# DMA transposes in place of TensorE transposes for the normalised input of a fused macaron layer

## The chip, the cores and the metric

The kernel runs on the 8 cores of one Trainium2 chip. Every core runs the same program on its own 2 of the 16 sequences; the cores exchange nothing. The metric is the device time of one execution in microseconds, taken on the slowest core. The two runs shown of the kernel before took 3048.14 and 3431.18 us (median 3239.66).

## The reference

Input x is (16, 2048, 1024) in float32. The layer is a feed-forward block (FFN), an attention block and the same FFN again, each on a layer-normalised input and each added to the residual stream.

```python
def ffn(x, w_gate, w_up, w_down):             # hidden size 3072, int32 weights, scale 1/127
    wg, wu, wd = (w.astype(x.dtype) / 127 for w in (w_gate, w_up, w_down))
    gate = einsum('bsd,hd->bsh', x, wg)
    up   = einsum('bsd,hd->bsh', x, wu)
    return einsum('bsh,dh->bsd', silu(gate) * up, wd)

def attn(x, ln_g, ln_b, Wq, bq, Wk, bk, Wv, bv):   # 16 heads of 64, not causal
    xn = layernorm(x) * ln_g + ln_b
    q, k, v = xn @ Wq + bq, xn @ Wk + bk, xn @ Wv + bv    # split in heads
    w = softmax(q k^T / 8)
    return w v

x = x + 0.5 * ffn(layernorm(x), ...)
x = x + attn(layernorm(x), ...)
x = x + 0.5 * ffn(layernorm(x), ...)
```

## The kernel before, in words

**Units.** The work of a core is cut into 23 units that run in a fixed order: for sequence 0 the first FFN (one unit of 1024 rows, which also converts the integer weights and stores them as bf16, and two of 512 rows), then four QKV units of 512 rows; then the first FFN of sequence 1 in four units, beside which the attention of sequence 0 runs; four QKV units of sequence 1; the second FFN of sequence 0 in four units, beside which the attention of sequence 1 runs; and the second FFN of sequence 1 in four units with nothing beside them. Units with attention beside them are called shared (`u.shared`).

**Ticks.** A unit is a list of ticks (`Unit.ticks`): phase, index i, and step k. An FFN unit of 512 rows has 24 gate and up steps i ("gu") of 16 ticks, one matmul each, and 8 down steps i ("dn") of 24 ticks, two matmuls each. A QKV unit has 24 steps i of 8 ticks: 16 for q and k, 8 for v. Each engine walks the same list and emits what it has to do at a tick: `ffn_pe`, `ffn_dve`, `ffn_sp` and so on. That is the only planner: the place of an instruction in an engine's program is the (i, k) at which it is emitted, and what it waits for is written beside it as semaphore waits. An engine executes in its program's order, so whatever stands behind a waiting instruction waits too. This holds for SP as well, which issues nearly all loads, and all its DMAs go out on one queue.

**The input of a unit.** Rows are handled in tiles of 128 rows: 8 for the first unit, 4 for each of the other 22. The tiles of the next unit (`nx`) are prepared inside the current one: SP loads a tile (`x_load`, 128x1024 float32 into one of four buffers `xb`), VectorE computes mean and variance (`ln_stats`), GpSimd the reciprocal root (`ln_rstd`), VectorE writes the normalised tile in bf16 into one of two buffers `xntm` (`ln_norm`), TensorE transposes it in eight 128x128 pieces into a PSUM bank of psF (`transposes`, line 402), and VectorE copies the bank to the feature-major input `xnf` or `xnfB` (`evacuate`: one copy for an FFN unit, line 417; for a QKV unit eight instructions that also apply ln_g and ln_b, line 422). `ln_norm` of a tile waits until the tile two before it has been transposed. In a down phase this happens at i = 1 to 4, in a QKV unit at i = 5, 9, 13 and 17.

**Weights.** Gate and up weights come in slabs of 512 KB each into two slots of `wgs` and `wus` (line 676). Down weights come in quarters of 1536 KB into two slots of `wds` (`load_quarter`, line 704): the load of quarter c is emitted at dn i = 2(c-1), k = 1, waits until the down steps of quarter c-2 are done, that is until step i = 2(c-1) begins, and TensorE needs the quarter at i = 2c. The residual `rb` has four slots; its load for step i+2 (line 716) is emitted at step i and waits until the store of step i-2 has landed. In a QKV unit, the projection weights of pair c of q and k steps are loaded at i = 2(c-3) (line 884) and are needed at i = 2c.

Of the kernel before, what the change touches and what calls it, by code (L numbers as in the profile page):

```python
# [166 lines left out]
def build_program():  # L167
# [66 lines left out]
    xntm = at("xntm", 16384, 2 * 1024, BF16)  # L234
# [42 lines left out]
    s_rs = sem("s_rs")  # L277
    s_xn = sem("s_xn")
    s_tp = sem("s_tp")
    s_ev = sem("s_ev")  # L280

    d_wg = sems("d_wg", 2)
# [92 lines left out]
    def ln_rstd(e, t):  # L375
# [4 lines left out]
        e.tensor_tensor(rsb[:, c:c + 1], veb[:, c:c + 1], half[:, 0:1],  # L380
                        op=ALU.pow).then_inc(s_rs, 1)

    def ln_norm(e, t):
        c = t % 4
        if t >= 2:
            e.wait_ge(s_tp, t - 1)
        e.wait_ge(s_rs, t + 1)
        e.tensor_scalar(out=xntm[:, (t % 2) * 1024:(t % 2 + 1) * 1024],
                        in0=xb[:, c * 1024:(c + 1) * 1024],
                        scalar1=mvb[:, c * 2:c * 2 + 1], scalar2=rsb[:, c:c + 1],  # L390
                        op0=ALU.subtract, op1=ALU.mult).then_inc(s_xn, 1)
# [18 lines left out]
        return xnfB if u.kind == "Q" and u.g % 2 == 1 else xnf  # L410

    def evacuate(e, t):
        u, l = TILES[t]
        x = input_of(u)
        e.wait_ge(s_tp, t + 1)
        if u.kind == "F":
            e.tensor_copy(
                x[:].rearrange("p (a t) -> p a t", a=8)[:, :, l * 128:(l + 1) * 128],
                tp_bank(t).rearrange("p (a t) -> p a t", a=8)).then_inc(s_ev, 1)
            return  # L420
        for dc in range(8):
            inst = e.tensor_scalar(
                out=x[:, dc * 512 + l * 128: dc * 512 + (l + 1) * 128],
                in0=tp_bank(t)[:, dc * 128:(dc + 1) * 128],
                scalar1=gch[:, dc:dc + 1], scalar2=bch[:, dc:dc + 1],
                op0=ALU.mult, op1=ALU.add)
        inst.then_inc(s_ev, 1)
# [22 lines left out]
    def ffn_pe(e, u, pv, nx):  # L450
        G, nb = u.G, 1 if u.shared else 2
        x, h = (xnf10, hsb10) if u.from_int else (xnf, hsb)
        after_shared = pv is not None and pv.shared
        for what, i, k in u.ticks():
            if what == "pro":
                if k == 6 and 1 <= i <= 4:
                    transposes(e, u.t0 + i - 1)
            elif what == "gu":
                j = u.j0 + i
                hc, th = u.piece(i)  # L460
                J = u.J0 + hc // 2
                sl = J % 2
                if k == 0:
                    if hc % 2 == 0 and th == 0:
                        if u.from_int:
                            e.wait_ge(s_cv[0], J + 1)
                            e.wait_ge(s_cv[1], J + 1)
                        else:
                            e.wait_ge(d_wg[sl], 16 * ((J - 12) // 2 + 1))
                            e.wait_ge(d_wu[sl], 16 * ((J - 12) // 2 + 1))  # L470
                    if hc == 0:
                        e.wait_ge(s_ev, u.t0 + 4 * (th + 1))
                    if j >= nb:
                        e.wait_ge(s_gc, j - nb + 1)
                    if i == 0 and after_shared:
                        if u.shared:
                            e.wait_ge(s_do, u.R0 - 1)
                        else:
                            e.wait_ge(s_exp, 1024)
                if k == 8:  # L480
                    if j >= nb:
                        e.wait_ge(s_h, j - nb + 1)
                    if i == 0 and after_shared and u.shared:
                        e.wait_ge(s_do, u.R0)
                w, out = (wgs, gate_bank(u, j)) if k < 8 else (wus, up_bank(u, j))
                dc = k % 8
                o = sl * 2048 + dc * 256 + (hc % 2) * 128
                inst = e.matmul(out, w[:, o:o + 128],  # L488
                                x[:, dc * G + th * 512: dc * G + (th + 1) * 512],
                                start=(dc == 0), stop=(dc == 7))  # L490
                if k == 7:
                    inst.then_inc(s_g, 1)
                if k == 15:
                    inst.then_inc(s_u, 1)
                if u.from_int and i == 1 and k in (3, 9, 15):
                    transposes(e, u.t0 + 4 + k // 6)
                    if k == 15:
                        transposes(e, u.t0 + 7)
                if u.chain:
                    bound_pe(e, 1 - u.s, i, k)  # L500
            elif what == "dn":
                oq, tp = i // u.tp, i % u.tp
                R = u.R0 + i
                Q = u.Q0 + oq
                if k == 0:
                    if tp == 0:
                        if u.from_int:
                            e.wait_ge(s_cv[2], 3 * (Q + 1))
                        else:
                            e.wait_ge(d_wd[Q % 2], 16 * ((Q - 4) // 2 + 1))  # L510
                    if i == 0:
                        e.wait_ge(s_gc, u.j0 + u.nu)
                        e.wait_ge(s_h, u.j0 + u.nu - u.nth)
                        if after_shared and not u.shared:
                            e.wait_ge(s_y, 128)
                    if R >= 2:
                        e.wait_ge(s_do, R - 1)
                    if u.shared and nx is not None and 0 <= i - 2 < nx.nl:
                        e.wait_ge(s_ev, nx.t0 + i - 1)
                if k == 12 and nx is not None and 1 <= i <= nx.nl:  # L520
                    if u.shared:
                        e.wait_ge(s_do, R)
                    elif i == 1 and after_shared:
                        e.wait_ge(s_do, u.R0)
                    transposes(e, nx.t0 + i - 1)
                a = k // 12
                out = down_bank(u, R)[:, a * 256:(a + 1) * 256]
                for hc in (2 * (k % 12), 2 * (k % 12) + 1):
                    if i == 0 and a == 0 and hc == 23:
                        e.wait_ge(s_h, u.j0 + u.nu)  # L530
                    o = hc * G + tp * 256 + a * 128
                    inst = e.matmul(out, h[:, o:o + 128],  # L532
                                    wds[:, (Q % 2) * 6144 + hc * 256:
                                        (Q % 2) * 6144 + (hc + 1) * 256],
                                    start=(hc == 0), stop=(hc == 23))
                if k == 23:
                    inst.then_inc(s_dn, 1)
            yield
# [18 lines left out]
    def ffn_dve(e, u, pv, nx):  # L557
# [53 lines left out]
        for what, i, k in u.ticks():  # L611
# [38 lines left out]
            elif what == "dn":  # L650
# [7 lines left out]
                    if 2 * u.tp <= i < 2 * u.tp + 3:  # L658
                        convert_dn(9 + i - 2 * u.tp)
                if nx is not None:  # L660
                    if k == 3 and 1 <= i <= nx.nl:
                        ln_norm(e, nx.t0 + i - 1)
                    if k == 4 and i < nx.nl:
                        ln_stats(e, nx.t0 + i)
                    if k == 18 and 1 <= i <= nx.nl:
                        if nx.kind == "Q" and nx.g == 0 and i == 1:
                            e.wait_ge(d_cst, 64)
                        evacuate(e, nx.t0 + i - 1)
                if k == 23 and i == u.nd - 1:
                    residual(i)  # L670
            yield
# [7 lines left out]
    def ffn_sp(e, u, pv, nx):  # L679
# [59 lines left out]
        for what, i, k in u.ticks():  # L739
# [41 lines left out]
            elif what == "dn":  # L781
# [8 lines left out]
                if nx is not None and nx.kind == "Q" and i == 0 and k == 2:  # L790
# [2 lines left out]
                    e.wait_ge(s_u, u.j0 + u.nu)  # L793
                    for c in range(4):
                        projection_load(e, nx, c)
                if nx is not None and k == 5 and 1 <= i <= nx.nl:
                    x_load(e, nx.t0 + i + 3)
            yield

    def ffn_pool(e, u, pv, nx):  # L800
# [85 lines left out]
    def qkv_pe(e, u, pv, nx):  # L886
# [18 lines left out]
        for what, i, k in u.ticks():  # L905
            if what == "qk":
                n = 16 * g + i
                P = 8 * (4 * s + g) + i // 2
                if k == 0:
                    if i == 0:  # L910
                        e.wait_ge(s_ev, u.t0 + 4)
                        if g == 0:
                            after(e, s_exp, 512 * s)
                    if i % 2 == 0:
# [10 lines left out]
            else:  # L925
# [12 lines left out]
                if k == 7:  # L938
# [3 lines left out]
                    if g == 3 and iv == 7:  # L942
# [2 lines left out]
                        e.transpose(nbank[0:16, 256:384], nrun[:, 0:16], identf[:])  # L945
                        e.transpose(nbank[0:16, 384:512], nrun[:, 16:32], identf[:]
                                    ).then_inc(s_np, 1)
            if nx is not None and k == 0 and i >= 5 and i % 4 == 1 and (i - 5) // 4 < 4:
                if i == 5 and g == 0:
                    e.wait_ge(s_do, pv.R0 + pv.nd)  # L950
                transposes(e, nx.t0 + (i - 5) // 4)
            yield

    def qkv_act(e, u, pv, nx):
# [22 lines left out]
    def qkv_dve(e, u, pv, nx):  # L977
# [46 lines left out]
        for what, i, k in u.ticks():  # L1024
# [6 lines left out]
            if nx is not None:  # L1031
# [2 lines left out]
                    ln_stats(e, nx.t0 + l)  # L1034
                if k == 2 and i % 4 == 3 and l < 4:
                    ln_norm(e, nx.t0 + l)
                if k == 1 and i >= 6 and i % 4 == 2 and l - 1 < 4:
                    evacuate(e, nx.t0 + l - 1)
            if k == 7 and i == 23:
                value(7)  # L1040
            yield
# [1 line left out]
    def qkv_sp(e, u, pv, nx):  # L1043
        s, g = u.s, u.g
        for what, i, k in u.ticks():
# [15 lines left out]
            if k == 3 and 1 <= i <= 8:  # L1061
# [3 lines left out]
                e.dma_start(qs[s].ap()[i - 1][:, g * 512:(g + 1) * 512],  # L1065
                            stg[:, sl * 512:(sl + 1) * 512]).then_inc(d_qs[sl], 16)
            if nx is not None and k == 4 and i % 4 == 3 and (i - 3) // 4 < 4:
                x_load(e, nx.t0 + (i - 3) // 4 + 4)
            if i == 17 and k == 1 and nx.kind == "F":
                e.wait_ge(s_qk, 64 * (s + 1))  # L1070
# [328 lines left out]
```

## Time and profile before

| | |
|---|---|
| profiled execution, us | 3052.02 |
| span of the slowest core (core 0), us | 3050.4 |
| spans of the 8 cores, us | 3037.6 to 3050.4 |
| granted TensorE clock, share of full speed | 0.996 to 0.999 |
| TensorE matmul busy | 2985.9 us, 98% |
| VectorE, ScalarE, GpSimd busy | 37%, 46%, 10% |
| DMA, mean over the span | 178 GB/s; 544.40 MB in 168343 packets |
| share of the 16 DMA engines' time | SP's queue 46.3%, GpSimd's 7.1% |

By stages of core 0, worked out from the times at which units begin: the first sequence's FFN from 23 to 566 us, its QKV to 746, the first shared stage to about 1575, QKV of sequence 1 to about 1655 and beyond it to 1755, the second shared stage to about 2530, and the last four FFN units to the end.

How to read it: busy time is the union of an engine's instructions. A matmul of 512 columns has a duration of 379 ns in the records, and successive ones start 216 ns apart, so what an instruction costs TensorE is read from the starts of its neighbours and not from its duration. A wait row says how long an engine stood idle and which event ended it.

### The profile page before, as it was taken

The page shows a single profiled execution, that of the slowest core. Times are in us where ns is not written, and L with a number is a line of the kernel's source. Part 1 is how long each engine was busy: PE and PEld are TensorE (multiplying, and loading weights), DVE is VectorE, ACT ScalarE, POOL GpSimd, SP SyncE. Part 2 cuts the span into 40 slices and gives each one's busy share as a digit, 9 for nine tenths or more (in the row PEclk, how much of TensorE's full clock was granted, in tenths as well). Part 3 has the DMA queues.
Part 4 walks back from the last instruction along what each step waited for, and adds up shares of the span by engine and source line. Part 5 has one row for each costly group of instructions (what it writes and reads, how often), then busy time and mean ns, then how long its engine had stood idle before and what let it go on. Part 6 is the DMA issues. An engine that isn't in the chain of part 4 may idle for free.

```text
span 3050.4 us, 67320 instructions; the slowest of 8 cores (3037.6 to 3050.4 us)
## 1 busy us (share of the span) xinstructions
PE 2985.9 (98%) x25354; PEld 1676.9 (55%) x25354; DVE 1143.3 (37%) x2112; ACT 1391.5 (46%) x1539; POOL 318.0 (10%) x560
## 2 busy tenths in 40 slices
PE   6999899999999999999999999999999999999999
PEld 3467365644465474564555446547456465747556
DVE  5442122565343433424446543342443431313311
ACT  1110101121777867777732277786777772010110
POOL 1111010100011010010110001101011010101000
PEclk9999999999999999999999999999999999999999
DMA  8967778655345254363466534434436344646554
GB/s 273 308 230 232 193 245 249 224 180 178 107 160 179 101 185 148 116 214 112 158 200 194 177 110 156 168 133 156 146 131 213 109 157 174 235 166 215 178 175 159
DMA packets 168343, 544.40 MB, mean 178 GB/s; under 512 B 18272, under 2 KB 67424, under 8 KB 156256
## 3 DMA queue, kind: packets, MB, share of 16 engines
q1 hardware_dynamic: 146272, 464.59, 46.3%
q0 software_dynamic: 21760, 75.51, 7.1%
q8 instruction: 214, 3.51, 0.5%
q14 instruction: 97, 0.79, 0.1%
HBM read 462.44 MB, written 83.89 MB: 179 GB/s over the span
## 4 chain that ended last, share of the span: by engine, by line
PE 88%; DMA 6%; DVE 2%; issue 2%; ACT 1%; SPq 0%; POOL 0%; DVEq 0%; ACTq 0%; POOLq 0%
PE psF L488 20%; PE psS L488 18%; PE psF L532 11%; PE psV L532 10%; PE psV L1193 9%; PE psS L1176 8%; PE psS L919 7%; DMA wus<-wuT 2%; PE psS L934 2%; PE psV L934 2%; DMA wint<-L_ffn_w_up 2%; PE psF L402 1%; ACT eb L1214 1%; DMA wds<-wdT 1%; DVE hsb L578 0%
## 5 line engine op out<-in xcount | busy, mean ns | idle before, releaser
L1214 ACT ACTIVATE eb<-psS,cb 128x1024 bf16<-128x1024 f32 x1024 | 1083.5, 1110 | 365.1 <-PE psS L1176 365.1
L550 ACT ACTIVATE thb<-psS 128x512 f32<-128x512 f32 x192 | 114.6, 597 | 834.8 <-PE psS L488 827.8
L1193 PEld LDWEIGHTS psV<-Vs,eb 128*128 128x128 bf16 x8192 | 341.3, 97 | 268.3 <-issue 187.7
L488 PE MATMUL psF<-xnf,wus 128*128 128x512 bf16 x1536 | 411.4, 379 | 5.1 <-DVE hsb L578 4.7
L488 PE MATMUL psF<-xnf,wgs 128*128 128x512 bf16 x1536 | 411.0, 379 | 1.1 <-DVE gsb L627 0.7
L1193 PE MATMUL psV<-Vs,eb 128*128 128x65 bf16 x8192 | 409.8, 193 | 0.0
L532 PE MATMUL psF<-wds,hsb 128*128 128x256 bf16 x3072 | 396.8, 273 | 0.0
L488 PE MATMUL psS<-xnf,wgs 128*128 128x512 bf16 x1536 | 368.8, 383 | 17.3 <-DMA wus<-wuT 12.8
L488 PE MATMUL psS<-xnf,wus 128*128 128x512 bf16 x1536 | 363.5, 379 | 1.8 <-DVE hsb L578 1.8
L532 PE MATMUL psV<-wds,hsb 128*128 128x256 bf16 x3072 | 344.3, 274 | 4.9 <-DMA wds<-wdT 4.9
L532 PEld LDWEIGHTS psV<-wds,hsb 128*128 128x128 bf16 x3072 | 300.9, 98 | 43.1 <-issue 5.7
L578 DVE TENSOR_TENSOR hsb<-psS,thb 128x512 bf16<-128x512 f32 x192 | 132.4, 691 | 497.9 <-PE psS L488 494.9
L1176 PE MATMUL psS<-qst,kst 64*128 64x512 bf16 x2048 | 311.5, 381 | 4.2 <-ACT eb L1214 4.2
L532 PEld LDWEIGHTS psF<-wds,hsb 128*128 128x128 bf16 x3072 | 275.6, 98 | 35.5 <-issue 8.5
L570 DVE SCALAR_TENSOR_TENSOR thb<-thb,gsb 128x512 f32<-128x512 f32 x192 | 135.7, 707 | 359.1 <-ACT thb L553 359.1
L488 PEld LDWEIGHTS psS<-xnf,wgs 128*128 128x128 bf16 x1536 | 150.6, 99 | 202.7 <-issue 28.9
L488 PEld LDWEIGHTS psS<-xnf,wus 128*128 128x128 bf16 x1536 | 150.4, 98 | 184.4 <-issue 5.2
L627 DVE COPY gsb<-psF 128x512 f32<-128x512 f32 x192 | 132.5, 690 | 178.8 <-PE psF L488 178.5
L488 PEld LDWEIGHTS psF<-xnf,wus 128*128 128x128 bf16 x1536 | 129.0, 98 | 123.3 <-issue 25.7
L1243 POOL TENSOR_TENSOR xacc<-xacc,ytm 128x256 f32<-128x256 f32 x128 | 91.0, 728 | 970.9 <-DVE ytm L1229 951.1
L488 PEld LDWEIGHTS psF<-xnf,wgs 128*128 128x128 bf16 x1536 | 129.7, 98 | 111.8 <-issue 13.2
L1176 PEld LDWEIGHTS psS<-qst,kst 64*128 64x128 bf16 x2048 | 59.3, 94 | 187.2 <-issue 187.1
(89 smaller groups left out, 1903.7 us busy)
## 6 DMA issues: line engine op xcount, KB each, us to landing
wgs<-wgT SPq DMA_DIRECT2D x168, 512.0 KB, 3.7
wus<-wuT SPq DMA_DIRECT2D x168, 512.0 KB, 4.8
wds<-wdT SPq DMA_DIRECT2D x56, 1536.0 KB, 8.1
xb<-L_attn_x SPq DMA_DIRECT2D x32, 512.0 KB, 6.4
rb<-L_attn_x SPq DMA_DIRECT2D x64, 256.0 KB, 7.1
x1s<-rb POOLq DMA_DIRECT2D x64, 256.0 KB, 6.2
xb<-x1s SPq DMA_DIRECT2D x32, 512.0 KB, 6.2
wgs<-w SPq DMA_DIRECT2D x32, 512.0 KB, 5.5
```

The source lines that it names most:

```text
L488: inst = e.matmul(out, w[:, o:o + 128], x[:, dc * G + th * 512: dc * G + (th + 1) * 512], start=(dc == 0), stop=(dc == 7))
L532: inst = e.matmul(out, h[:, o:o + 128], wds[:, (Q % 2) * 6144 + hc * 256: (Q % 2) * 6144 + (hc + 1) * 256], start=(hc == 0), stop=(hc == 23))
L550: e.activation(th, gate_bank(u, j), AF.Silu, scale=QS).then_inc(s_gc, 1)
L570: e.scalar_tensor_tensor(out=t, in0=t, scalar=1.0, in1=gsb[:, sl * 512:(sl + 1) * 512], op0=ALU.add, op1=ALU.mult).then_inc(s_t, 1)
L578: e.tensor_mul(out, up_bank(u, j), t).then_inc(s_h, 1)
L627: e.tensor_copy(gsb[:, (j % 2) * 512:(j % 2 + 1) * 512], gate_bank(u, j)).then_inc(s_gc, 1)
L919: inst = e.matmul(qk_bank(n), w_slot(P)[:, o:o + 128], x[:, k * 512:(k + 1) * 512], start=(k == 0), stop=(k == 7))
L934: inst = e.matmul(v_bank(n), x[:, k * 512 + ti * 128: k * 512 + (ti + 1) * 128], wds[:, ov * 4096 + k * 512: ov * 4096 + (k + 1) * 512], s ...
L1176: inst = e.matmul(bank(psS, 2 * (i % 2) + par), kst[64 * par:64 * par + 64, hp * 2048 + r * 128: hp * 2048 + (r + 1) * 128], qst[64 * par: ...
L1193: inst = e.matmul(bank(psV, par)[:, qt * 65:(qt + 1) * 65], eb[:, (i % NE) * 1024 + par * 512 + qt * 128: (i % NE) * 1024 + par * 512 + (q ...
L1214: e.activation(eb[:, (i % NE) * 1024:(i % NE + 1) * 1024], psS[:, (i % 2) * 1024:(i % 2 + 1) * 1024], AF.Exp, bias=cb8[:, hp:hp + 1], scal ...
L1243: e.tensor_tensor(x, x, y.rearrange("p (q c) -> p q c", q=4), op=ALU.add).then_inc(s_xa, 1)
```

## The change

The first unit's 8 tiles stay as they were. For the 88 tiles of the other 22 units, the TensorE transposes, the psF banks they went through, and the VectorE evacuations are gone. Instead SP issues one DMA transpose per tile from `xntm` (128x1024 bf16, 256 KB) to the tile's columns in `xnf` or `xnfB`; each destination row is eight runs of 128 elements, 256 bytes. Its completion semaphores (`d_t`, four in turn) take the place of the evacuation's where TensorE starts a unit, and of the transposes' where `ln_norm` reuses an `xntm` buffer, so VectorE now waits for a DMA there. For a QKV unit, ln_g and ln_b are applied in place by eight VectorE instructions of 128x512 (`gains`) once all four tiles have landed, at dn i = 7, k = 3 or at QKV i = 20, k = 1.

In a down phase the transposes are emitted on SP at (i, k) = (1, 8), (3, 10), (3, 16) and (5, 12), the fourth tile's `ln_norm` and the last `x_load` move from i = 4 to i = 5. In a QKV unit they are emitted at i = 3, 7, 11, 15, k = 4.

```diff
+    def await_tile(e, t):
+        e.wait_ge(d_t[t % 4], 16 * ((t - 8) // 4 + 1))
     def ln_norm(e, t):
         c = t % 4
-        if t >= 2:
+        if t >= 10:
+            await_tile(e, t - 2)
+        elif t >= 2:
             e.wait_ge(s_tp, t - 1)
...
+    def transpose(e, t):
+        u, l = TILES[t]
+        e.wait_ge(s_xn, t + 1)
+        e.dma_start_transpose(
+            input_of(u)[:].rearrange("p (a t) -> p a t", a=8)[:, :, l * 128:(l + 1) * 128],
+            xntm[:, (t % 2) * 1024:(t % 2 + 1) * 1024]).then_inc(d_t[t % 4], 16)
+    def gains(e, u):
         x = input_of(u)
+        for l in range(4):
+            await_tile(e, u.t0 + l)
         for dc in range(8):
             inst = e.tensor_scalar(
-                out=x[:, dc * 512 + l * 128: dc * 512 + (l + 1) * 128],
-                in0=tp_bank(t)[:, dc * 128:(dc + 1) * 128],
+                out=x[:, dc * 512:(dc + 1) * 512], in0=x[:, dc * 512:(dc + 1) * 512],
...
@@ ffn_pe, gate and up @@
-                    if hc == 0:
-                        e.wait_ge(s_ev, u.t0 + 4 * (th + 1))
+                    if hc == 0 and u.from_int:
+                        e.wait_ge(s_ev, 4 * (th + 1))
+                    elif hc == 0:
+                        for l in range(4):
+                            await_tile(e, u.t0 + l)
@@ ffn_pe, down @@
-                    if u.shared and nx is not None and 0 <= i - 2 < nx.nl:
-                        e.wait_ge(s_ev, nx.t0 + i - 1)
-                if k == 12 and nx is not None and 1 <= i <= nx.nl:
-                    if u.shared:
-                        e.wait_ge(s_do, R)
-                    elif i == 1 and after_shared:
-                        e.wait_ge(s_do, u.R0)
-                    transposes(e, nx.t0 + i - 1)
@@ ffn_dve, down @@
-                    if k == 3 and 1 <= i <= nx.nl:
-                        ln_norm(e, nx.t0 + i - 1)
+                    if k == 3 and i in (1, 2, 3, 5):
+                        ln_norm(e, nx.t0 + min(i, 4) - 1)
...
+                    if nx.kind == "Q" and k == 3 and i == 7:
+                        e.wait_ge(d_cst, 64)
+                        gains(e, nx)
@@ ffn_sp, down @@
-                if nx is not None and k == 5 and 1 <= i <= nx.nl:
-                    x_load(e, nx.t0 + i + 3)
+                if nx is not None and k == 5 and i in (1, 2, 3, 5):
+                    x_load(e, nx.t0 + min(i, 4) + 3)
+                if nx is not None and (i, k) in ((1, 8), (3, 10), (3, 16), (5, 12)):
+                    if i == 1:
+                        e.wait_ge(s_u, u.j0 + u.nu)
+                    transpose(e, nx.t0 + (i - 1) // 2 + (1 if i == 5 or k == 16 else 0))
@@ qkv_pe @@
-            if nx is not None and k == 0 and i >= 5 and i % 4 == 1 and (i - 5) // 4 < 4:
-                if i == 5 and g == 0:
-                    e.wait_ge(s_do, pv.R0 + pv.nd)
-                transposes(e, nx.t0 + (i - 5) // 4)
@@ qkv_sp @@
             if nx is not None and k == 4 and i % 4 == 3 and (i - 3) // 4 < 4:
+                if i == 3 and g == 0:
+                    e.wait_ge(s_dn, pv.R0 + pv.nd)
+                elif i == 3:
+                    e.wait_ge(s_v, 32 * s + 8 * g)
+                transpose(e, nx.t0 + (i - 3) // 4)
                 x_load(e, nx.t0 + (i - 3) // 4 + 4)
```

**TensorE, down phase of a unit without attention.** The first fence is the program before (psV is the down accumulator, wds the down weights, hsb the hidden activations), the second the changed one.

```order
L532 MATMUL psV<-wds,hsb 128x256 x72
L402 MATMUL psF<-ident,xntm 128x128 x8
L532 MATMUL psV<-wds,hsb 128x256 x48
L402 MATMUL psF<-ident,xntm 128x128 x8
L532 MATMUL psV<-wds,hsb 128x256 x48
```

```order
L543 MATMUL psV<-wds,hsb 128x256 x384
```

Four groups of eight transposes are gone from between the 384 down matmuls, and nothing has come in their place.

**SP, down phase of the second of the last four units.** The changed program, from the residual loads of steps i = 2 and 3 on (rb residual, xb the next unit's rows, wds a quarter of the down weights); the bracket is what the instruction waits for.

```order
L362 DMA xb_43<-x2s1 128x1024 [waits s_xn,d_xo0,d_xo1,d_xo2,d_xo3]
L430 DMA_TRANSPOSE xnf_51<-xntm_44 128x8x128 [waits s_u,s_xn]
L714 DMA wds_50<-wdT 128x6144 [waits s_dn]
L726 DMA rb_45<-x2s1 128x2x256 [waits d_ro0]
L362 DMA xb_43<-x2s1 128x1024 [waits s_xn,d_xo0,d_xo1,d_xo2,d_xo3]
L726 DMA rb_45<-x2s1 128x2x256 [waits d_ro1]
L362 DMA xb_43<-x2s1 128x1024 [waits s_xn,d_xo0,d_xo1,d_xo2,d_xo3]
L430 DMA_TRANSPOSE xnf_51<-xntm_44 128x8x128 [waits s_xn] x2
L714 DMA wds_50<-wdT 128x6144 [waits s_dn]
L726 DMA rb_45<-x2s1 128x2x256 [waits d_ro2]
```

A transpose stands ahead of the second quarter's load and a pair of them ahead of the third's. Before, the same places held only the xb and rb loads.

**SP, second QKV unit.** The changed program (wgs and wus are here slots of projection weights, stg the q results on their way to DRAM).

```order
L1076 DMA qs<-stg 128x512 [waits s_qe] x2
L430 DMA_TRANSPOSE xnf<-xntm 128x8x128 [waits s_v,s_xn]
L362 DMA xb<-x1s 128x1024 [waits s_xn,d_ro0,d_ro1,d_ro2,d_ro3]
L899 DMA wgs<-w 128x2048 [waits s_qk]
L1076 DMA qs<-stg 128x512 [waits s_qe] x2
L899 DMA wus<-w 128x2048 [waits s_qk]
L1076 DMA qs<-stg 128x512 [waits s_qe] x2
L430 DMA_TRANSPOSE xnf<-xntm 128x8x128 [waits s_xn]
L362 DMA xb<-x1s 128x1024 [waits s_xn,d_ro0,d_ro1,d_ro2,d_ro3]
L899 DMA wus<-w 128x2048 [waits s_qk]
```

Each transpose stands directly ahead of an xb load and a projection load; four of them are spread over the unit.

## Rows read from the trace of the kernel before

**Rows 1.** The page, part 1: an engine's busy time, share, instructions.

```profile
PE 2985.9 (98%) x25354; PEld 1676.9 (55%) x25354; DVE 1143.3 (37%) x2112; ACT 1391.5 (46%) x1539; POOL 318.0 (10%) x560
```

**Rows 2.** Waits of TensorE: who waited for whom, total us, times, longest.

```profile
PE psF L402 <- DVE xntm L388: 21.2, 7, 10.5
...
PE psV L532 <- DMA wds<-wdT: 4.9, 3, 2.7
...
PE psS L919 <- ACT stg L973: 1.1, 1, 1.1
```

**Rows 3.** Groups by line: count, busy us, mean ns, idle before.

```profile
L402 PE MATMUL psF<-ident,xntm 128*128 128x128 bf16 x768 | 60.5, 223 | 21.2 <-DVE xntm L388 21.2
...
L422 DVE TENSOR_SCALAR xnf<-psF,gch,bch 128x128 bf16<-128x128 bf16 x128 | 33.7, 336 | 5.9 <-PE psF L402 5.7
```

**Rows 4.** Timeline of TensorE, down phase without attention: start, us.

```profile
2620.03 8.02 PE L532 MATMUL psV<-wds,hsb 128*128 128x256 bf16 x72
2627.89 0.61 PE L402 MATMUL psF<-ident,xntm 128*128 128x128 bf16 x8
2628.34 5.40 PE L532 MATMUL psV<-wds,hsb 128*128 128x256 bf16 x48
...
2645.39 18.52 PE L532 MATMUL psV<-wds,hsb 128*128 128x256 bf16 x168
2663.75 1.89 PE L488 MATMUL psS<-xnf,wgs 128*128 128x512 bf16 x8
```

**Rows 5.** Timeline of TensorE in the second QKV unit.

```profile
621.14 0.61 PE L402 MATMUL psF<-ident,xntm 128*128 128x128 bf16 x8
621.59 1.67 PE L919 MATMUL psS<-xnfB,wus 128*128 128x512 bf16 x7
...
623.20 1.89 PE L919 MATMUL psS<-xnfB,wus 128*128 128x512 bf16 x8
...
625.03 1.89 PE L919 MATMUL psS<-xnfB,wus 128*128 128x512 bf16 x8
```

**Rows 6.** Timeline of TensorE in a shared down phase.

```profile
894.41 0.61 PE L402 MATMUL psF<-ident,xntm 128*128 128x128 bf16 x8
894.86 0.38 PE L532 MATMUL psF<-wds,hsb 128*128 128x256 bf16 x2
```

**Rows 7.** Timeline of SP's queue in the down phase of rows 4.

```profile
2640.55 0.37 SPq L716 DMA_DIRECT2D rb<-x2s  x1
...
2642.57 0.32 SPq L704 DMA_DIRECT2D wds<-wdT  x1
...
2653.29 0.37 SPq L716 DMA_DIRECT2D rb<-x2s  x1
```

**Rows 8.** DMA of 2620 to 2664 us: rates by slice; an issue's size, landing.

```profile
GB/s 359 371 102 7 0 0 0 60 134 410 112 101 179 391 357 376 370 375 332 171 187 209 252 360 395 410 377 359 411 275 79 57 290 196 343 413 387 391 391 406
...
wds<-wdT SPq DMA_DIRECT2D x3, 1536.0 KB, 9.6
```

**Rows 9.** DMA of 612 to 657 us, the second QKV unit.

```profile
q1 hardware_dynamic: 2880, 7.34, 52.5%
...
wus<-w SPq DMA_DIRECT2D x4, 512.0 KB, 5.6
```

**Rows 10.** SBUF tile qst (128 KB loads, 128 rows): time to landing.

```profile
DMA to landing us min/median/max: 2.2/4.3/9.5
```

**Rows 11.** SBUF tile rb (256 KB loads, 256 rows of 1 KB): time to landing.

```profile
DMA to landing us min/median/max: 2.5/6.3/15.3
```

**Rows 12.** Timeline of SP's queue, shared down phase: two quarters of down weights.

```profile
908.16 0.33 SPq L704 DMA_DIRECT2D wds<-wdT  x1
...
925.65 0.33 SPq L704 DMA_DIRECT2D wds<-wdT  x1
```

**Rows 13.** Timeline of SP's queue, second QKV unit: a projection load.

```profile
619.39 0.38 SPq L884 DMA_DIRECT2D wgs<-w  x1
```

**Rows 14.** DMA of 566 to 612 us, the first QKV unit.

```profile
wus<-w SPq DMA_DIRECT2D x4, 512.0 KB, 8.6
```

More of the change, by code:

```diff
@@ L279, in build_program @@
     s_tp = sem("s_tp")
+    d_t = sems("d_t", 4)
     s_ev = sem("s_ev")
@@ L412, in evacuate @@
     def evacuate(e, t):
-        u, l = TILES[t]
-        x = input_of(u)
[L415 to L420, printed above, removed]
+        e.wait_ge(s_tp, t + 1)
+        e.tensor_copy(
+            xnf10[:].rearrange("p (a t) -> p a t", a=8)[:, :, t * 128:(t + 1) * 128],
+            tp_bank(t).rearrange("p (a t) -> p a t", a=8)).then_inc(s_ev, 1)
+    def transpose(e, t):
+        u, l = TILES[t]
+        e.wait_ge(s_xn, t + 1)
[3 more added lines that the diff above has]
+    def gains(e, u):
+        x = input_of(u)
+        for l in range(4):
+            await_tile(e, u.t0 + l)
         for dc in range(8):
             inst = e.tensor_scalar(
-                out=x[:, dc * 512 + l * 128: dc * 512 + (l + 1) * 128],
-                in0=tp_bank(t)[:, dc * 128:(dc + 1) * 128],
+                out=x[:, dc * 512:(dc + 1) * 512], in0=x[:, dc * 512:(dc + 1) * 512],
                 scalar1=gch[:, dc:dc + 1], scalar2=bch[:, dc:dc + 1],
@@ L660, in ffn_dve @@
                 if nx is not None:
-                    if k == 3 and 1 <= i <= nx.nl:
-                        ln_norm(e, nx.t0 + i - 1)
+                    if k == 3 and i in (1, 2, 3, 5):
+                        ln_norm(e, nx.t0 + min(i, 4) - 1)
                     if k == 4 and i < nx.nl:
                         ln_stats(e, nx.t0 + i)
[L665 to L668, printed above, removed]
+                    if nx.kind == "Q" and k == 3 and i == 7:
+                        e.wait_ge(d_cst, 64)
+                        gains(e, nx)
                 if k == 23 and i == u.nd - 1:
@@ L910, in qkv_pe @@
                     if i == 0:
-                        e.wait_ge(s_ev, u.t0 + 4)
+                        e.wait_ge(s_ev, 8 + 4 * s + g + 1)
                         if g == 0:
@@ L1036, in qkv_dve @@
                     ln_norm(e, nx.t0 + l)
-                if k == 1 and i >= 6 and i % 4 == 2 and l - 1 < 4:
-                    evacuate(e, nx.t0 + l - 1)
+                if k == 1 and i == 20 and nx.kind == "Q":
+                    gains(e, nx)
             if k == 7 and i == 23:
```

## The prediction, made before the changed kernel ran

> **What bounds the kernel now.** I read the busy shares first, then the waits of TensorE, then TensorE's own timeline. TensorE is busy 98% of a span of 3050.4 us, no other engine reaches half [rows 1]. Its waits are short: the largest, 21.2 us for `xntm`, is the start of the program and the first unit, which the change leaves alone; waits for down weights sum to 4.9 us and the single one for ScalarE's q results to 1.1 us [rows 2]. So TensorE's instruction stream is the path, in all stages, and an instruction taken out of it is time off the end, as long as no new wait appears. A new wait can only come through what the change moves to DMA.
>
> **What is removed.** 22 units of 4 tiles lose eight transposes each: 704 of the 768 [rows 3]. Their price is the distance between starts, not their duration of 223 ns. In a down phase the eight transposes start at 2627.89 and the next down matmul at 2628.34: 0.45 us [rows 4]. It is 0.45 in a QKV unit [rows 5] and 0.45 in a shared down phase [rows 6]. 88 x 0.45 = 39.6 us, all of it on the path. VectorE also loses its evacuations, for a QKV unit four bursts of eight instructions at 336 ns [rows 3]; it is idle over half the span and TensorE is not waiting for it there, so that is worth nothing.
>
> **What is added on VectorE.** `gains`, 8 instructions of 128x512 bf16, once per QKV unit. Nearest row: 336 ns for a 128x128 one from PSUM [rows 3]. Before, a burst of eight such (2.7 us) stood in the v steps without a wait of TensorE for it; four times the columns could make it up to four times as long (10.8 us), reading SBUF in bf16 could make it shorter. I take about the old burst, cost 0. The upper end, 10.8 against a tolerance near 2.7, is 8 us for each of 8 units, 65 us; I think it unlikely because a 336 ns instruction of 128 columns is mostly fixed cost.
>
> **What is added on SP and in its queue.** The trace before has no DMA transpose. Two numbers matter: S, for how long SP is held in issuing one, and D, for how long it holds the DMA queue against the load behind it. S: a load of 128 rows holds SP 0.32 us, one of 256 rows 0.37 [rows 7]. A tile has 1024 runs of 256 bytes. Extrapolating the difference (0.05 per 128 runs) gives 0.7; if the whole 0.37 scaled with runs, 1.5. Lower end 0.32. I take 0.7. D from below: 256 KB at the best rate of this phase, 413 GB/s [rows 8], is 0.63 us. From above: in the second QKV unit 2880 packets hold the 16 engines 52.5% of 45 us, 131 ns per packet on one engine [rows 9]; 1024 packets over 16 engines at that price are 8.4 us. Between: the quickest landing of a 128-run load is 2.2 us [rows 10], of a 256-run load 2.5 [rows 11], 0.3 more per 128 runs; 1024 runs are 8 times that, D = 2.4, and the transpose lands after 2.2 + 7 x 0.3 = 4.3 us. I take 2.4, since it comes from runs of the nearest size, and keep 0.63 and 8.4 as ends.
>
> **Down phases without attention (5 that carry transposes: two of sequence 0, three at the end).** A down step is 48 matmuls; 168 take 18.36 us [rows 4], so 5.25 us. SP issues the residual load of step 5 at 2640.55, then the xb load, then (new) the pair of transposes at about 2641.6; the third quarter's load, which went out at 2642.57 [rows 7], now stands behind them. TensorE needs that quarter at step 6, which begins 72 matmuls after 2645.39, at 2653.3: 10.7 us after the issue, and such a load took 9.6 us in this phase [rows 8]. Allowance 1.1 us, and the pair begins 1.0 us before the load would have gone. The pair holds the way for S + 2D = 0.7 + 4.8 = 5.5 (the second is issued while the first moves). Stall 5.5 - 1.0 - 1.1 = 3.4 us, 17 us over five phases. The single transpose at i = 1 has a whole step (5.25 us) before the second quarter's load is released, and costs nothing. The last one, at i = 5, follows a residual load that waits for a store until 2653.29 [rows 7]; it lands near 2654 + 4.3 + 1.5 behind the xb load = 2660, before the next unit begins at 2663.75 - 1.8 = 2662. Cost 0, but only 2 us spare.
>
> **Shared down phases (8).** Quarters are 925.65 - 908.16 = 17.5 us apart [rows 12]; with the 9.6 us landing the allowance is 7.9, above the pair's 5.5. Cost 0. The long first unit has twice the steps per quarter. Cost 0.
>
> **QKV units (8).** A step lasts 1.83 us (623.20 to 625.03) [rows 5]. The projection load issued at 619.39 [rows 13] is needed six steps later, 11.0 us, and lands after 5.6 [rows 9]: allowance 5.4 against S + D = 3.1. Cost 0. In the first unit of each sequence the queue also loads the v weights and such a load takes 8.6 us [rows 14]: allowance 2.4, short by 0.7, four times in two units: 5.6, say 5 us. The q stores hold four slots; a store behind a transpose has four steps (7.3 us) against a landing of about 5.6 before ScalarE waits, and three PSUM banks give TensorE two steps more, so 3.1 us late is absorbed; before, TensorE waited once, 1.1 us [rows 2]. `gains` waits for the fourth tile, issued at i = 15 and wanted after about 4 steps, 7 us, against 4.3.
>
> **Sum.** -39.6 + 17 + 5 = -18 us. The profiled execution took 3052.0 us (span 3050.4 and 1.6 around it): 3052 - 18 = **3034 us**. The two runs shown are 3048 and 3431; the profiled execution agrees with the first, and the median between them, 3240, is no time the kernel takes, so the sum stands on 3052. About 2% (61 us: 2991 and 3113) is what a measurement of this kernel can tell from no change.
>
> **What the skill says.** The Trainium skill, DMA: Bandwidth & Descriptors, section "Latency and other measured facts", states 261 GB/s as the effective bandwidth of DMA transposes on one kernel. By that a tile is 1.0 us, and the stalls nearly vanish: 0.7 + 2.0 - 2.1 = 0.6 us in five phases, 3 us, and 3015 us in all; it is an estimate from that page, near rival one.
>
> **Rivals.** *One: the transposes hide wholly.* If D is near its lower end, the allowances above cover everything: 3052 - 39.6 = 3012 us. For it: the bytes added are 88 x 256 KB = 23 MB on 544. Against it: runs of 256 bytes are shorter than anything the loads use. Chance 0.30.
>
> *Two, on the other side: the queue is held too long.* With S = 0.7 the new stalls are 5 (2D - 1.4) in the plain down phases and 8 (D - 1.7) in the first QKV units; they eat 39.6 us at D = 3.4. Above D = 4.1 the shared phases join with 8 (2D - 8.2), above 4.7 the other QKV units with 24 (D - 4.7); 101 us, 2% slower than before, are reached near D = 5.2. At the upper end, D = 8.4 and S = 1.5: down phases 5 x (18.3 - 2.1) = 81, shared 8 x (18.3 - 8.9) = 75, QKV units 4 x 8.4 = 33.6 us beside the 23.5 that their queue already needs of 45, 12.3 too much in each of 8, 98: together 254, minus 39.6, 3266 us. For it: 131 ns per packet, the phases already at 350 to 413 GB/s, and one queue for everything. Against it: the packets behind the 131 ns carry ten times the bytes of a run. Chance 0.20 for D above 5.2, and 0.08 for 3.4 to 5.2, between 3052 and 3113.
>
> A rule of the skill makes this rival worse. The Trainium skill, VectorE: DVE Perf Modes, section "The three transpose paths", gives 1309 ns for a 128x128 bf16 transpose by DMA against 390 by TensorE; if eight followed one another a tile would hold the queue 10.5 us (an estimate from that page), and the sum would be near 3380 us. For TensorE the trace differs: eight in 0.45 us, 56 ns each [rows 4].
>
> *Three: more than the instructions.* VectorE's relief and freed psF banks could shorten other waits, but those left sum to some 10 us: 3002 at best, and faster than 2991 needs 21 us more than I can find. Chance of over 2%: 0.03. That TensorE's stream would not shorten at all is excluded by the order of the program.
>
> **How the numbers follow.** Forecast 0.39 (its own range 3018 to 3052), rival one 0.30, middle ground 0.08, rival two 0.20, rival three 0.03. Faster 0.03, within 2% 0.39 + 0.30 + 0.08 = 0.77, slower 0.20. The range goes from 3005, just below full hiding, to 3140, which takes in the beginning of rival two (D up to 5.8) and leaves out some 0.15 above and 0.04 below.
>
> **What would show it.** TensorE's L402 group down to 64 and its busy time down by 40 us. Waits of the down matmuls for wds: 17 us more, at step 6 of five phases; none in shared phases. Waits of the projections for `wgs` and `wus` in the first QKV units, some 5 us. SP's transposes at 0.3 to 1.5 us each, landing in 4 to 5 us. Landing above 8 us, waits of TensorE for `xnf` at a unit's start, or VectorE waiting in `ln_norm`, would make the prediction wrong on the slow side; no wds waits at all, on the fast side.

## The result: no gain, 0.3% slower

The changed kernel took 3061.2 us (median of 23 runs); the kernel before, run beside it, 3051.7 us (median of 21). The ratio of the comparable runs is 1.0031, with a 95% interval of 1.0022 to 1.0039. The forecast was 3034, with a range of 3005 to 3140: the time lies inside the range, but it moved the other way, by +9 us where -18 was forecast. (Some executions of either kernel had one half of the chip at a lower clock for their whole length; the ratios leave them out.)

The spans and the granted clock of the cores of the changed kernel, cores 2 and 6 being the slowest and the fastest:

```profile
core 2: 3062.3 us, clock 0.992
...
core 6: 3038.7 us, clock 0.993
```

Before, the cores lay between 3037.6 and 3050.4 us at 0.996 to 0.999; now they spread over 24 us. The page of the changed kernel (core 2), its first part, and then the third part: SP's queue with packets, MB and share of the 16 engines:

```profile
PE 2944.4 (96%) x24368; PEld 1641.7 (54%) x24650; DVE 1062.0 (35%) x1864; ACT 1392.0 (45%) x1539; POOL 317.2 (10%) x560
...
q1 hardware_dynamic: 239200, 487.67, 52.4%
```

TensorE's busy time fell by 41.5 us against [rows 1], close to the 39.6 of the 704 missing transposes (282 matmul records are missing from this trace, which overstates the fall, and a lower clock, below, understates it). The span did not follow: what was taken out of the instruction stream came back as idle time and as slower matmuls. The waits of TensorE (who waited for whom: total us, times, longest):

```profile
PE psV L543 <- DMA wds<-wdT: 23.7, 6, 5.9
...
PE psS L507 <- DMA wus<-wuT: 18.7, 9, 4.9
PE psV L949 <- DVE Vs L1013: 7.2, 6, 3.4
...
PE psS L949 <- DMA wds<-w: 2.9, 2, 1.6
...
PE psS L934 <- ACT stg L984: 2.4, 2, 2.0
```

Waits for down weights were 4.9 us on core 0 [rows 2] and are 23.7 on core 2. The v matmuls' wait for VectorE (L949 <- Vs) was not among core 0's waits before.

Where this happens shows best by stretches of the program. I took the start of each unit's first gate or projection weight load and of its first down or v weight load from the traces of all eight cores, and averaged the lengths:

| stretch | before, us | changed, us | difference |
|---|---|---|---|
| long first unit, down phase | 86.3 | 84.2 | -2.0 |
| 8 shared down phases, each | 65.6 to 68.9 | 63.8 to 67.2 | -1.6 to -1.8 |
| 4 QKV units inside their sequence, each: q and k / v | 30.5 / 14.4 | 29.1 / 14.7 | -1.3 / +0.3 |
| last QKV unit of each sequence: q and k / v | 30.5 / 14.7 | 29.1 / 14.2 | -1.3 / -0.4 |
| first QKV unit, sequence 0: q and k / v | 30.5 / 14.4 | 31.3 / 17.5 | +0.7 / +3.1 |
| first QKV unit, sequence 1: q and k / v | 31.7 / 14.5 | 33.4 / 18.6 | +1.7 / +4.1 |
| 5 plain down phases with transposes | 44.5, 45.2, 43.8, 43.8, 43.8 | 48.3, 48.1, 48.0, 48.7, 44.6 | +3.8, +2.9, +4.2, +4.9, +0.8 |
| mean span of the eight cores | 3042.8 | 3048.6 | +5.8 |

So the change does what was forecast in 15 of the 22 units in which tiles are prepared (23.7 us less) and pays it all back in seven (26.2 us more); the other 3 us lie in the gate and up stretches, most of them in two units of the first sequence. One of the seven, the down phase of [rows 4], on TensorE of core 2 (start, duration, idle before):

```profile
2615.53 31.60 PE L543 MATMUL psV<-wds,hsb 128*128 128x256 bf16 x288
2651.62 12.31 PE L543 MATMUL psV<-wds,hsb 128*128 128x256 bf16 x96 [4.48 <-DMA wds<-wdT]
```

The four groups of transposes are gone, as they should be. But after 288 matmuls, that is at step 6, TensorE waits 4.48 us for the fourth quarter of down weights (c = 3, the "third" of the prediction, which counts from 0), and the 96 matmuls behind it take 12.31 us, where 96 at full clock take 10.6 (first row of the profile of core 7 under e_fill). SP's queue in the same phase shows why the load is late:

```profile
2636.40 0.32 SPq L362 DMA_DIRECT2D xb<-x2s  x1
2636.82 6.53 SPq L430 DMA_TRANSPOSE xnf<-xntm  x2
2643.44 0.54 SPq L714 DMA_DIRECT2D wds<-wdT  x1
```

The pair of transposes holds SP for 6.53 us, and the quarter's load, which went out 2.0 us after the residual load of step 5 before [rows 7], goes out 7.7 us after it. Over the whole run a transpose holds SP like this (min/median/max in ns), and lands after:

```profile
L430 SPq DMA_TRANSPOSE xnf<-xntm x72: 1231/1486/8242, 211.3 to 2907.3; - x72
...
DMA to landing us min/median/max: 3.0/6.1/15.4
```

The second thing is the clock. The same down phase before (core 0) and now (core 2); the number behind the brackets is the granted clock, its mean over the stretch:

```profile
2619.00:2664.00 45.00, 45.00 (x424) 39.86 (x423) 16.79 (x28) 0.16 (x1) 8.48 (x15) 1.00 0.77 263
...
2619.00:2668.00 49.00, 44.47 (x373) 37.20 (x373) 13.23 (x22) 0.60 (x1) 8.62 (x15) 0.97 0.81 248
```

The trace lists each stretch in which TensorE was granted 0.5 of its clock, which is 1.2 GHz of 2.4. Before, these stretches sum to 17.9 us per core on the mean; now to 48.2. In the five plain down phases it was 0.9 us and is 20.1, in the rows behind the waits for wds. At half clock half of the time is lost: (48.2 - 17.9) / 2 = 15 us per core.

The sum over the eight cores' means then closes: -39.6 for the transposes, +30.6 for waits (82.1 us per core now, 51.5 before), +15.1 for the clock, +6.1; the mean span rose by 5.8. The remaining 6 us up to the profiled span's +11.9 are the spread of the cores: in these two executions the slowest core was 7.6 us above the mean before and is 13.7 above it now. Not all of that is the change's doing. Over all comparable executions the slowest core lies 7.7 us above the mean before and 10.2 us now, and no core is the slowest as a rule; so 2.5 us come from the spread and 6.4 from the mean span (3041.4 and 3047.8).

### The profile page after: what moved, and what is told of

Its sections match the earlier page's. It is cut to its first block, busy times and chain, and to the rows that moved or that the text cites. A ratio compares the mean times of both kernels' runs of the same rounds, so it can differ in the third digit from the quotient of the medians.

```text
span 3062.3 us, 65323 instructions; the slowest of 8 cores (3038.7 to 3062.3 us)
## 1 busy us (share of the span) xinstructions
PE 2944.4 (96%) x24368; PEld 1641.7 (54%) x24650; DVE 1062.0 (35%) x1864; ACT 1392.0 (45%) x1539; POOL 317.2 (10%) x560
## 4 chain that ended last, share of the span: by engine, by line
PE 83%; DMA 8%; DVE 3%; issue 3%; ACT 2%; SPq 1%; POOL 0%; DVEq 0%; ACTq 0%; POOLq 0%
PE psF L507 19%; PE psS L507 18%; PE psF L543 11%; PE psV L1209 9%; PE psV L543 8%; PE psS L1192 8%; PE psS L934 6%; DMA wus<-wuT 2%; DMA wint<-L_ffn_w_up 2%; DMA wds<-wdT 2%; PE psV L949 1%; PE psS L949 1%; ACT eb L1230 1%; SPq L430 1%; DMA xnfB<-xntm 1%
## 5 line engine op out<-in xcount | busy, mean ns | idle before, releaser
L507 PE MATMUL psF<-xnf,wus 128*128 128x512 bf16 x1470 | 395.2, 379 | 9.1 <-DVE hsb L589 5.8
L507 PE MATMUL psF<-xnf,wgs 128*128 128x512 bf16 x1426 | 385.9, 379 | 7.5 <-DMA wus<-wuT 0.8
L543 PE MATMUL psV<-wds,hsb 128*128 128x256 bf16 x3072 | 348.6, 278 | 23.7 <-DMA wds<-wdT 23.7
```

What stands on the lines that cost most here:

```text
L507: inst = e.matmul(out, w[:, o:o + 128], x[:, dc * G + th * 512: dc * G + (th + 1) * 512], start=(dc == 0), stop=(dc == 7))
L543: inst = e.matmul(out, h[:, o:o + 128], wds[:, (Q % 2) * 6144 + hc * 256: (Q % 2) * 6144 + (hc + 1) * 256], start=(hc == 0), stop=(hc == 23))
```

## The experiments

Theory 1: the transposes are work in one ordered queue. Each holds SP and the DMA engines for some time, the loads behind it land late, TensorE waits, and behind the waits it runs at half clock for a while. Rivals were the bytes alone, the transposing itself, and a lack of room in the queue in any order. The ratios are to the kernel before, run beside each.

The edits are shown against a form of the changed kernel in which `BY_PE` says for which units TensorE transposes the tiles and `DN_AT` holds the places of a down phase; with `BY_PE` true for unit 0 alone it emits the changed kernel's instructions, but that form itself was not timed.

### e_copy: the same bytes, long runs, no transposing

```diff
-        e.dma_start_transpose(
-            input_of(u)[:].rearrange("p (a t) -> p a t", a=8)[:, :, l * 128:(l + 1) * 128],
+        e.dma_start(
+            input_of(u)[:, l * 1024:(l + 1) * 1024],
             xntm[:, (t % 2) * 1024:(t % 2 + 1) * 1024]).then_inc(d_t[t % 4], 16)
```

> The changed kernel with each DMA transpose replaced by a plain copy of the same 256 KB in 128 runs of 2 KB, same place, same waits (the tiles are not transposed). Theory 1 (each transpose holds SP and its queue because it is 1024 short runs; the loads behind it come late; TensorE waits, and after the wait runs for some us at half clock): both holds vanish, TensorE's waits for wds go back to about 1 us per core and half-clock time from 48 to about 20 us per core; 39.6 us of transposes saved, about 4 given back by the gains bursts: 3012 to 3020 us, and the slowest core near the others. Rival (the added traffic of 23 MB on a busy queue is enough, whatever its form): 3045 to 3062.

Measured: 3036.9 us, ratio 0.9956 (0.9941 to 0.9972). Neither theory had it: it lies 17 us above the upper end of theory 1 and 8 below the rival. Waits for wds in the plain down phases stayed at 8.5 us, not about 1, and half clock is at 31.7 us per core, not about 20. In mean spans it is 3027.2, where -39.6 alone would give 3003.2. So even with plain copies of 256 KB in 2 KB runs, 88 times at these places, the change costs 24 us beside what it saves; the changed kernel's 3048.6 makes that 45. The stretches say where: some 10 in the plain down phases (8.5 us of waits and 6.4 of half clock there), 7 in the first QKV units, 3 in the `gains` bursts of the ordinary ones, and most of the rest in a gate and up stretch of the first sequence. Added copies of any form are part of the price, and theory 1 was too narrow there. How much of it is the bytes and how much SP's hold and VectorE's new waits, this run does not separate.

### e_runs: the same bytes in 256-byte runs, no transposing

```diff
-        e.dma_start_transpose(
+        e.dma_start(
             input_of(u)[:].rearrange("p (a t) -> p a t", a=8)[:, :, l * 128:(l + 1) * 128],
-            xntm[:, (t % 2) * 1024:(t % 2 + 1) * 1024]).then_inc(d_t[t % 4], 16)
+            xntm[:, (t % 2) * 1024:(t % 2 + 1) * 1024].rearrange("p (a t) -> p a t", a=8)
+        ).then_inc(d_t[t % 4], 16)
```

> The changed kernel with each DMA transpose replaced by a plain copy of the same 256 KB in 1024 runs of 256 bytes at the same destinations (the tiles are not transposed). If the short runs are the price (theory 1): within 6 us of the changed kernel, 3055 to 3065, SP held over 1 us by each. Rival (the transposing itself, or its issue, is the price, runs are cheap): 3015 to 3030, SP held 0.4 to 0.7 us by each.

Measured: 3047.1 us, ratio 0.9990 (0.9979 to 1.0001): between the two. SP's part, first of e_copy, then of e_runs, with their queue's share:

```profile
L461 SPq DMA_DIRECT2D xnf<-xntm x72: 470/471/1729, 210.8 to 2888.5; - x72
...
q1 hardware_dynamic: 158944, 487.67, 49.3%
```

```profile
L461 SPq DMA_DIRECT2D xnf<-xntm x72: 599/600/3303, 209.5 to 2897.7; - x72
...
q1 hardware_dynamic: 237792, 487.67, 50.1%
```

The queue's share times the span, less the 46.3% of 3050.4 us of before, over 88 tiles, gives 0.95 us per tile for the plain copy, 1.28 for the short runs and 2.19 for the transpose. SP is held 0.47, 0.60 and 1.49 us. The mean spans step the same way: 3027.2, 3037.6, 3048.6. Both the run length and the transposing count: about alike in the span (10 and 11 us), the transposing more in D and S. The expectations split the same way: the time fits neither, and SP's hold of 0.60 us is what the rival had said, not theory 1's "over 1 us".

### e_behind: transposes behind the quarters' loads

```diff
-DN_AT = ((1, 8), (3, 10), (3, 16), (5, 12))
+DN_AT = ((1, 8), (2, 8), (4, 8), (5, 12))
```

> The changed kernel with the transposes of a down phase emitted at (1,8), (2,8), (4,8), (5,12): the second and third each stand behind a quarter's load in place of a pair ahead of one. Theory 1 (order in the queue decides): TensorE's waits for wds in the five plain down phases fall from about 3.8 us each to under 1, the half clock behind them goes too: 17 + 9 us less, 3033 to 3042 us. Rival (the queue has no room for the transposes in these phases, in whatever order): waits stay above 2 us each, 3052 or more.

Measured: 3043.0 us, ratio 0.9975 (0.9959 to 0.9992), just outside the expected 3033 to 3042, but 18 us below the changed kernel (17 by the ratios) with nothing but the places of two transposes altered. Waits of the plain down phases fell from 18.9 to 6.3 us per core in all five (1.3 each, expected under 1), half clock there from 20.1 to 2.6. The five phases are 44.2, 44.8, 43.8, 44.0 and 42.1 us long, together 19 us shorter than in the changed kernel, which is the whole gain. SP of core 2 in one of them:

```profile
2623.69 0.33 SPq L382 DMA_DIRECT2D xb<-x2s  x1
2624.30 0.44 SPq L754 DMA_DIRECT2D wds<-wdT  x1
2630.26 0.37 SPq L766 DMA_DIRECT2D rb<-x2s  x1
2630.72 5.23 SPq L461 DMA_TRANSPOSE xnf<-xntm  x1
2636.04 0.53 SPq L766 DMA_DIRECT2D rb<-x2s  x1
```

One transpose holds SP 5.23 us here, and no load that TensorE is waiting for stands behind it. Yet the first four phases are within 0.4 us of their lengths with TensorE transposes; only the last is clearly shorter (42.1 after 43.8), beside which no x tiles are loaded. Where the transposes stand was most of it. The edit does two things at once, though: it puts the second and third behind a quarter's load, and it parts the pair. A pair kept together behind the load was not run, nor were transposes issued from another engine than SP.

### e_hybrid: DMA transposes only where they paid

```diff
+BY_PE = lambda k: k in (0, 2, 3, 4, 12, 20, 21, 22)   # units (0 to 22) whose tiles TensorE transposes
```

> DMA transposes only for units that are prepared where the segments became shorter (the long first unit's down phase, the eight shared down phases, the QKV units but the first of each sequence); TensorE transposes as before in the plain down phases and in the two first QKV units. By the segments of the trace of the changed kernel: -2.0 for the first unit, 8 x -1.75 shared, 4 x -1.0 and 2 x -1.7 for QKV units: 23 us below the kernel before, 3026 to 3033. Rival (the transposes also slow loads of other stages or of the neighbouring core, and the slowest core pays): 3040 or more.

Measured: 3025.9 us, ratio 0.9916 (0.9899 to 0.9933): 0.8% faster than the kernel before. The stretches fell as listed (mean span 3019.5, that is -23.3; expected -23), half clock is at 22.1 us and waits at 52.6 us per core, near before. The DMA transposes of 60 tiles, prepared in the first unit, the shared down phases and six QKV units, harm nothing elsewhere, and the rival falls.

### e_fill: TensorE kept busy where it waited

```diff
+                            if i == 6 and not u.shared and nx is not None:
+                                for f in range(24):
+                                    e.matmul(bank(psF, 0)[:, 0:256], h[:, 0:128],
+                                             h[:, 0:256],
+                                             start=True, stop=True)
                             e.wait_ge(d_wd[Q % 2], 16 * ((Q - 4) // 2 + 1))
```

> The changed kernel with 24 matmuls of 256 columns on data at hand (2.6 us, into a PSUM bank that nothing reads) ahead of TensorE's wait for the fourth quarter (i = 6) in the five plain down phases. Theory 1 (the clock falls because TensorE stood idle some us there): the waits shrink from about 3.8 us each to 1 to 2, and the half-clock time of these phases from 20 us per core in all five to under 6; the phases become some 1 to 2 us shorter each although work was added, 3052 to 3058 us in all. Rival (the half clock has nothing to do with the wait): the half-clock time stays near 20 us and the phases get no shorter.

Measured: 3053.5 us, ratio 1.0009 (0.9994 to 1.0024). Waits in the plain down phases fell from 18.9 to 9.5 us in all five, half clock from 20.1 to 6.0. With 13 us of useless matmuls added, the five phases together are 236.2 us long, after 237.8; "1 to 2 us shorter each" was expected and did not come. One of them on core 7:

```profile
2635.32 10.64 PE L584 MATMUL psV<-wds,hsb 128*128 128x256 bf16 x96 [0.47 <-DMA wds<-wdT]
2645.80 2.78 PE L563 MATMUL psF<-hsb 128*128 128x256 bf16 x24
2650.81 12.31 PE L584 MATMUL psV<-wds,hsb 128*128 128x256 bf16 x96 [2.23 <-DMA wds<-wdT]
```

96 down matmuls take 10.64 us behind a wait of 0.47, and 12.31 behind one of 2.23: here the wait was only shortened, and the clock still fell. In the second plain phase the wait went down only from 4.2 to 3.4 us, half clock stayed at 3.8, and that phase became 1.8 us longer. In the other four the waits fell to 2 us or less and half clock to between 0 and 0.9 us. So half clock follows the idle time, and the rival, that it has nothing to do with the wait, falls. That the total is 7 us below the changed kernel is more than the phases give (1.6); the rest lies in stretches that differ from run to run, and I don't count it.

### e_split: the gains burst in two

```diff
-                if k == 1 and i == 20 and nx.kind == "Q":
-                    gains(e, nx)
+                if k == 1 and i in (20, 21) and nx.kind == "Q":
+                    gains(e, nx, range(0, 4) if i == 20 else range(4, 8))
```

> The changed kernel with the gains burst of a QKV unit cut in two, four instructions at i = 20 and four at i = 21, with the v evacuation between them. Theory 1 (the 3.3 us burst holds up the v evacuation that TensorE waits for): the 0.6 us waits of the v matmuls in the four ordinary units vanish, their v phases go from 14.7 to 14.0 or 14.1 us, 3 us in all, and 1 to 3 us more in the two first units: 4 to 6 us below the changed kernel. Rival (those waits are for the fourth tile's landing): only the first units' waits exist through it, so the ordinary ones stay at 14.7.

Measured: 3051.9 us, ratio 1.0014 (0.9997 to 1.0030); the v phases of the four ordinary units are 14.2 us, after 14.7, and of their 0.6 us wait 0.1 is left. The first units' v phases went from 17.5 to 15.5 and from 18.6 to 16.9. Together some 5 us, as expected in sum and by the ratios, but less of it in the ordinary units (1.7, expected 3) and more in the first ones (3.6, expected 1 to 3). In the first units VectorE also waits for the landing of the fourth tile; in the changed kernel, VectorE of core 2 in the first QKV unit:

```profile
613.83 2.67 DVE L439 TENSOR_SCALAR xnfB<-xnfB,gch,bch 128x512 bf16<-128x512 bf16 x8 [0.84 <-DMA xnfB<-xntm]
616.41 0.69 DVE L1013 TENSOR_TENSOR Vs<-psV,bvb 128x512 bf16<-128x512 f32 x1
```

The v evacuation stands behind the eight `gains`, which stand behind a DMA; TensorE's next v matmul stood 1.5 us for it. In the first units both causes are there, burst and landing.

### e_best2: the hybrid, split gains, one down phase more

```diff
-BY_PE = lambda k: k in (0, 2, 3, 4, 12, 20, 21, 22)
+BY_PE = lambda k: k in (0, 2, 3, 4, 12, 20, 21)
```

with the order of e_behind and the gains of e_split.

> The hybrid with two things more: the gains burst cut in two, and DMA transposes (at (1,8), (2,8), (4,8), (5,12)) also in the down phase of the last unit but one, which has no loads of x beside it. By segments: hybrid 3026, minus 3.0 for four v phases, minus 1.7 for that down phase: 3019 to 3024 us.

Measured: 3025.2 us median, ratio 0.9915 (0.9895 to 0.9934); the profiled execution took 3020.3. The median lies just above the expected 3019 to 3024, and against e_hybrid the ratio is no different. The mean span of the profiled execution is 3015.1, 4.4 us below e_hybrid's: the down phase in question is 42.0 instead of 43.8, four v phases 14.2 instead of 14.7. Over all comparable executions the mean span is 3014.6 against 3017.6. So the second is some 3 us better on the mean of the cores, and no difference is shown in the metric, the slowest core.

## Why the prediction was wrong, step by step

The forecast was -18 us, -17.6 before rounding. The mean span rose by 5.8, a miss of 23.4, and the two sizes behind it are 15.1 us of half clock, which the sum did not have, and 8.6 us of waits beyond the 22 that it had.

- **What a wait costs.** This is the step that failed most. The sum priced a stall at its idle time. It left out the half clock behind it: 15 us per core, 9.6 of them in the plain down phases. The trace before held it: 17.9 us of half clock per core, 8.1 of them in the unit in which TensorE waited 11.2 us for wus. I looked only at the mean clock, 0.996.
- **What bounds the kernel; what the transposes cost.** Right in the main. 0.45 us per tile: shared down phases are 1.6 to 1.8 us shorter for four tiles, q and k phases 1.3 for three. But the list of waits was short of its second largest, this one:

```profile
PE psS L488 <- DMA wus<-wuT: 12.8, 7, 4.5
```

With it core 0's waits other than those for `xntm` sum to 35 us, not to the "some 10" of rival three, and the kernel before ran at half clock for 8.1 us per core in the unit in which most of these waits lie.
- **Waits in plain down phases.** Right in place, and in size partly by luck: 17 us forecast, 18.9 against 1.6 before, at step 6, for wds. S was taken at 0.7, which is about right for 1024 plain runs (0.60), but a transpose takes 1.49; D was 2.4, near the 2.19 measured, though the runs from which it was derived need 1.28 and the transposing is the rest. The forecast had 3.4 us in each of five phases; 4.0, 3.2, 3.9, 4.4 and 1.8 were added.
- **First QKV units.** 5 us forecast, 9.1 of waits came and 3.8 of clock, and by another path: not the projection loads' (0.4 us in both units) but the v evacuation behind `gains` (5.0), ScalarE's q and k results (2.1) and the v weights (1.6). That VectorE, waiting for a DMA, holds up the evacuation was not in the sum as a price; I had checked only that the fourth tile lands in 7 us. With the 8.6 us landings of [rows 14] it does not. That 3.1 us of delay of the q stores "is absorbed" did not hold in these two units, if it is the stores that held ScalarE; that was not followed further.
- **gains at no cost.** Mis-sized. A burst takes 2.67 us from first to last, which is the 2.7 that was expected; but 2.7 was eight durations of 336 ns added up, and the old burst, at step 18 of a QKV unit, took less:

```profile
645.12 2.11 DVE L422 TENSOR_SCALAR xnf<-psF,gch,bch 128x128 bf16<-128x128 bf16 x8
```

The new burst is 0.6 us longer, it stands two steps later, and it costs TensorE 0.6 us in each of four units. Cut in two it costs 0.1 (e_split). Whether length or place makes the wait was not tried apart.
- **Shared down phases and ordinary QKV units hide the transposes.** Right, on nearly all cores; the down phases of the shared units lost nothing to waits.
- **The metric.** The time is the slowest core's, and DMA waits differ from core to core and from run to run: 2.5 us of the miss over all comparable executions, 6 in the profiled pair. The sum was made on one core.
- **What the two rates would have given.** By the 261 GB/s of the Trainium skill, DMA: Bandwidth & Descriptors, section "Latency and other measured facts", a tile would be 1.0 us, an estimate; here the queue spends 2.19 (120 GB/s), and the plain copy is the one near 1.0. By the 1309 ns per 128x128 of the Trainium skill, VectorE: DVE Perf Modes, section "The three transpose paths", eight one after another would be 10.5 us, an estimate; here eight in one DMA are far below that. The trace lies between both, and neither rival came.
- **The chances.** Within 2% had 0.77, and the time stayed there, but with the wrong sign. In this sum the gain was sure to 1 us, and every unknown stood on the other side; the middle ground between 3052 and 3113, where the time fell, should have had far more than 0.08.

## What to carry to other kernels

Price a stall on a busy TensorE at its idle time and at the half clock behind it, and look in the trace before for how long that lasts after a wait of such a size. Where one queue feeds everything, the question for an added transfer is which load stands behind it and how many microseconds that load has to spare, place by place: the same edit was worth -1.75 us in each shared phase and +3 to +5 in four of the five plain ones, and using it only where it had paid turned +0.3% into -0.8%. An operation that is moved to a DMA also moves its waiters: look at what stands behind the wait on the engine that now waits.

## What the hardware showed that I had not expected

- A DMA transpose of 128x1024 bf16 from SBUF to SBUF holds SP 1.23 us at least and 1.49 in the median, three times a plain copy of the same bytes (0.47) and 2.5 times one in the same 1024 runs (0.60); in busy phases up to 8.2 us. Plain loads in the plain down phase shown hold SP 0.3 to 0.5 us, and up to 1.1 right behind transposes. That the long holds come from a full queue was not tried apart.
- Waits of TensorE of 2 to 6 us were in most cases followed by some microseconds at 1.2 GHz; that made 18.9 us of waits in the plain down phases cost 29. On the eight cores of the changed kernel, behind the first 60 us, half clock followed 39 of 40 waits of 3.5 us or more, 29 of 37 of 2 to 3.5, and none of 38 of 1 to 2.
